# One row of heads 0, 2 and 4 fetched by SyncE from loaded byte offsets instead of by POOL's indirect gathers

## The chip, the cores and the metric

The kernel runs on one core of one Trainium2 chip. The metric is the device time of one execution in microseconds (us); lower is better. The kernel before takes 10689.28 us, the median of three runs (10684.57 to 10690.36). One core has five engines with an instruction queue each: PE (TensorE, matrix products), DVE (VectorE), ACT (ScalarE), POOL (GpSimd) and SP (SyncE). They wait for one another on semaphores only. In this kernel POOL issues the indirect gathers, and SP issues every other transfer.

## The reference

Four residual stages run over `x` (32 batches of 256 tokens of 128 values): a graph layer, a product-key attention over a large table, a second graph layer, and a slice-attention mixer. What matters here is the second. Each token has 8 heads; each head picks 16 of 16384 rows of a key table and a value table with softmax weights, and adds the weighted rows up:

```
q    = (x @ Wq_pk)...                        # two halves of a query per head
scores, idx = top_k(q . pk_keys, 16)         # for each half
final_scores, pk_idx = top_k(sums of pairs, 16)
final_indices = idx0 + 128 * idx1            # 16 rows for each token and head
w    = softmax(final_scores)
kv   = sum over the 16 rows of w * (keys_table[row], values_table[row])
```

The tokens then attend causally with these keys and values. In the kernel both tables lie side by side as `tables`, of 131072 rows of 256 floats (1 KB each): 32 batches x 256 tokens x 8 heads x 16 rows are 1,048,576 rows to fetch.

## The kernel before, in words

The 32 batches are software-pipelined. While the rows of batch b are gathered, PE, ACT and DVE also run `front(b+1)` (first graph layer, queries, the two top-k searches, which end in `fidx` and the copy to `idx_next`, L1091) and `back(b-1)` (the causal attention and the last two stages). On PE, ACT and DVE the three strands are interleaved by hand-written letters, `ORDER_PE`, `ORDER_ACT` and `ORDER_DVE`: each letter G, F or B takes the next piece of gather, front or back. An engine that waits in a G piece therefore also holds up the F and B pieces behind it.

The gathers of a batch are cut into 32 parts, numbered n = 0 to 31: two halves of 128 tokens (t), times 8 heads (h), times two parts of 8 rows. Part n writes slot n % 4 of `ring`. For each part

- POOL (L430, L434) waits until part n-4 has been added (semaphore `part_added`), and issues 8 indirect gathers. Each fetches one row of 1 KB for each of 128 tokens, at the indices in one column of `idx_cur`.
- ACT (L458, L461) waits until the 8 gathers have arrived and multiplies each of the 8 tiles by its weight, 8 ACTIVATE instructions.
- PE (L606, called from `gather`) adds the 8 tiles up with products by the identity matrix, 16 records in the trace for each part, and raises `part_added`.
- DVE (L981) saves the sum after two parts.

`handover` on DVE moves `idx_next` to `idx_cur` for each half (L974, semaphore `idx_ready`), once the last batch's half is scaled.

SP has little to do: in each batch it loads `xa`, `adja`, `mska` (L315, L316, L318) for the front of batch i+2, stores `res` (L330) and loads `adjc` (L326). Its queue is in order: a wait at its head holds all that is behind it.

Of the kernel before, what the change touches and what calls it, by code (L numbers as in the profile page):

```python
# [28 lines left out]
def build_program(nc, x, adj, nodemask, tables, w0T, b0, wqpk, keysT, wq, wo, w1, bt,  # L29
# [15 lines left out]
    PARTS = 2  # L45
    KP = K // PARTS
    RING = 4
    G = 64
    HD = 64
    DI = H * HD  # L50
# [8 lines left out]
    SCALE = float(D) ** -0.5  # L59
    NFRONT, NLOADS = 4, 22  # L60
    NPOOL = 22

    ctx = ExitStack()
    with ctx:
# [98 lines left out]
        cbm = sb("cbm", [P, G])  # L163
        Mp = sb("Mp", [P, H, G + 2])
        res = sb("res", [P, T, D])


        def place(buf, at, n):
# [42 lines left out]
        def v3(ap, a, b):  # L211
# [9 lines left out]

            f_loaded=48, f_xn=1, f_xnT_ps=1, f_xnT=1, f_hlin_ps=1, f_hs=1, f_adjT_ps=1, f_adjT=1,
            f_agg_ps=1, f_x1=1, f_x1n=1, f_x1nT_ps=1, f_x1nT=1, f_qp_ps=4, f_qp=4,
            f_sim_ps=4, f_sim=4, f_sim_used=2, f_fs=2, f_exp=2, f_weights=2, f_mid=1,

            idx_ready=2, part_scaled=PARTS * CH, part_added=PARTS * CH, chunk_saved=CH,

# [9 lines left out]
        )  # L237
        S = {name: ctx.enter_context(nc.semaphore(name)) for name in PER_BATCH}
        for name in ("w_front", "w_loaded", "s_pool", "s_act", "s_pe", "s_dve_a", "s_dve_w", "dve_step",
                     "pool_turn", "dve_turn", "pe_turn"):  # L240
            S[name] = ctx.enter_context(nc.semaphore(name))
        arrived = [ctx.enter_context(nc.semaphore(f"arrived{i}")) for i in range(RING)]
        block = ctx.enter_context(nc.Block())

# [62 lines left out]
        @block.sync  # L307
        def _(sp):
            def load_front(b):

                if after(b, 0):
                    sp.wait_ge(S["f_x1"], b)
                if after(b, 0):
                    sp.wait_ge(S["f_adjT_ps"], b)
                sp.dma_start(xa[:, :, :], x[b, :, :].rearrange("(t p) d -> p t d", p=P)).then_inc(S["f_loaded"], 16)  # L315
                sp.dma_start(adja[:, :, :],  # L316
                             adj[b, :, :].rearrange("(t p) d -> p t d", p=P)).then_inc(S["f_loaded"], 16)
                sp.dma_start(mska[:, :], nodemask[b, :, :]).then_inc(S["f_loaded"], 16)  # L318

            def load_back(b):  # L320

                if after(b, 0):
                    sp.wait_ge(S["c_adjT_ps"], b)
                if after(b, 0):
                    sp.wait_ge(S["c_xn2"], b)
                sp.dma_start(adjc[:, :, :], adj[b, :, :].rearrange("(t p) d -> p t d", p=P)).then_inc(S["c_adj"], 16)  # L326

            def store(b):
                sp.wait_ge(S["c_res"], b + 1)
                sp.dma_start(out[b, :, :].rearrange("(t p) d -> p t d", p=P), res[:, :, :]).then_inc(S["stored"], 16)  # L330


            load_front(0)
            front_loads = [(w0T_s[:, :], w0T), (b0_r, b0), (wqpk_s[:, :], wqpk), (keys_s[:, :, :], keysT)]
            for dst, src in front_loads:
                sp.dma_start(dst, src).then_inc(S["w_front"], 16)
            loads = [
                (wq_s[:, :], wq),
                (wo_s[:, :, :], wo.rearrange("(h p) n -> p h n", p=P)), (w1_s[:, :], w1),
                (wfx_s[:, :], wfxT), (in_s[:, :, :], inT.rearrange("(k p) n -> p k n", p=P)),  # L340
                (fcd_s[:, :, :], fcdT.rearrange("(k p) n -> p k n", p=P)),
                (hout_s[:, :, :], houtT.rearrange("(k p) n -> p k n", p=P)),
                (out_s[:, :, :], outT.rearrange("(k p) n -> p k n", p=P)),
                (bt_r, bt), (ob_r, outb), (bfx_r, bfx), (oT[0:1, 4, 0:G], bslice),
                (cw[:, :, :], convw), (cb[:, :], convb),
                (dtb_s[:, :], dtb.to_broadcast([P, H])), (roota[:, :], alog.to_broadcast([P, H])),
                (drep_s[:, :], drep), (nw_s[:, :], normw),
                (rtemp[:, :], temp.to_broadcast([P, H])),

                (oT[:, 0:4, 0:D], wx.rearrange("(k p) n -> p k n", p=P)), (sxn[:, 0:G], wsliceT),  # L350
                (sxn[:, G:G + KC], bx),
            ]
            for dst, src in loads:
                sp.dma_start(dst, src).then_inc(S["w_loaded"], 16)
            assert len(front_loads) == NFRONT and len(loads) == NLOADS
            load_front(1)
            load_back(0)
            load_front(2)
            with sp.Fori(1, NB - 2) as i:
                load_front(i + 2)  # L360
                store(i - 1)
                load_back(i)
            for i in (NB - 2, NB - 1):
                store(i - 1)
                load_back(i)
            store(NB - 1)
            sp.wait_ge(S["stored"], NB * 16)

            sp.wait_ge(S["pool_turn"], NB * (CH * PARTS + T))
            sp.wait_ge(S["dve_turn"], NB * T * 2)  # L370
            sp.wait_ge(S["pe_turn"], NB)


        @block.gpsimd
        def _(pool):
# [43 lines left out]
            def gather_batch(b):  # L419
                for j in range(CH):  # L420
                    t, h = divmod(j, H)
                    if h == 0:
                        pool.wait_ge(S["idx_ready"], b * 2 + (t + 1))
                        pool.sem_inc(S["pool_turn"], 1)
                    for part in range(PARTS):
                        n = PARTS * j + part
                        value = b * CH * PARTS + (n + 1 - RING)
                        if not (isinstance(value, int) and value <= 0):

                            pool.wait_ge(S["part_added"], value)  # L430
                        pool.sem_inc(S["pool_turn"], 1)  # L431
                        for k in range(KP):
                            s = h * K + part * KP + k
                            pool.indirect_dma_start(  # L434
                                out=ring[:, n % RING, k, :], out_offset=None, in_=tables,
                                in_offset=bass.IndirectOffsetOnAxis(ap=idx_cur[:, t, s:s + 1], axis=0),
                            ).then_inc(arrived[n % RING], 16)

# [6 lines left out]
        def _(act):  # L445
# [7 lines left out]
            def gather(b):  # L453
                for n in range(CH * PARTS):
                    t, h, part = n // (H * PARTS), n // PARTS % H, n % PARTS
                    act.wait_ge(S["idx_ready"], b * 2 + (t + 1))
                    full = 16 * KP
                    act.wait_ge(arrived[n % RING], b * (CH * PARTS // RING * full) + (n // RING + 1) * full)  # L458
                    for k in range(KP):
                        s = h * K + part * KP + k  # L460
                        last = act.activation(ring[:, n % RING, k, :], ring[:, n % RING, k, :], ACT.Copy,  # L461
                                              scale=w_cur[:, t, s:s + 1])
                    last.then_inc(S["part_scaled"], 1)
                    yield
# [139 lines left out]
        def _(pe):  # L604
# [20 lines left out]
            def gather(b):  # L625
                for n in range(CH * PARTS):
                    j = n // PARTS
                    value = b * CH + (j - 1)
                    if n % PARTS == 0 and not (isinstance(value, int) and value <= 0):
                        pe.wait_ge(S["chunk_saved"], value)  # L630
                    pe.wait_ge(S["part_scaled"], b * (PARTS * CH) + (n + 1))
                    for k in range(KP):
                        last = mm(bank[j % 2][:, 0:ROW], ident[:, :], ring[:, n % RING, k, :],
                                  n % PARTS == 0 and k == 0, n % PARTS == PARTS - 1 and k == KP - 1)
                    last.then_inc(S["part_added"], 1)
                    yield
# [238 lines left out]
        def _(dve):  # L875
# [108 lines left out]
            def front(b):  # L984
# [29 lines left out]
                for t in range(T):  # L1014
# [66 lines left out]
                    for h in range(H):  # L1081
                        yield
                        tt(hot[:, :, :], bc(fpf[:, h, :], NC), bm(iota_ps, K),  # L1083
                           ALU.is_equal).then_inc(S["dve_step"], step())
                        dve.wait_ge(S["dve_step"], steps())
                        tt(hot[:, :, :], hot[:, :, :], bm(cidx[:, h, :], K), ALU.mult).then_inc(S["dve_step"], step())  # L1086
                        dve.wait_ge(S["dve_step"], steps())
                        dve.tensor_reduce(out=fidx[:, h, :], in_=hot[:, :, :], axis=X,  # L1088
                                          op=ALU.add).then_inc(S["dve_step"], step())
                        dve.wait_ge(S["dve_step"], steps())  # L1090
                    copy(idx_next[:, t, :], fidx[:, :, :].rearrange("p a b -> p (a b)")).then_inc(S["f_sim_used"], 1)  # L1091
                    yield
                    dve.wait_ge(S["f_exp"], b * 2 + (t + 1))
# [256 lines left out]
```

## Time and profile before

| what | us |
|---|---|
| median of three runs | 10689.28 |
| the profiled execution's own time | 10689.41 |
| its span, first to last instruction | 10687.6 |
| POOL busy (74% of the span) | 7870.8 |
| PE busy (70%) | 7516.3 |
| DVE busy (56%) | 5989.9 |
| ACT busy (41%) | 4373.8 |

Busy time counts data instructions only. SP's instructions and those that issue transfers are not in it, so SP has no row in the table. A row of a timeline gives an instruction's start and duration, and in square brackets how long its engine was idle before it and what ended that. The engine name with a q (SPq, POOLq) stands for its instruction sequencer. The share of the chain of waits tells what the end of the program hung on, step by step, and "issue" is time in which an engine waited for nothing that the profile shows.

### The profile page before, as it was taken

To read this page: it belongs to the slowest core of one execution; us is meant where nothing else is said; L and a number is where in the kernel's file an instruction comes from. 1 tells how busy PE (TensorE), PEld (TensorE's weight loads), DVE (VectorE), ACT (ScalarE), POOL (GpSimd) and SP (SyncE) were. 2 spreads that over 40 slices of the span, in tenths; PEclk is the share of its full clock that TensorE was granted. 3 is DMA by queue.
4 is the path that set the end of the run, shared out by engine and by line. 5 is a ranking of instruction groups with operands and counts; after the bars stand their busy time and mean duration, and the time that the engine had idled before them with its cause. 6 is when DMAs were issued, how large, how long until landed. Compare 5 with 4: busy or idle time off the path is not lost.

```text
span 10687.6 us, 121439 instructions
## 1 busy us (share of the span) xinstructions
PE 7516.3 (70%) x35104; PEld 6138.8 (57%) x35104; DVE 5989.9 (56%) x23278; ACT 4373.8 (41%) x11010; POOL 7870.8 (74%) x8218
## 2 busy tenths in 40 slices
PE   4576777776667767677777777776677776777776
PEld 3465556655556655565655565555565555656554
DVE  5465555565555665555655555655555655556522
ACT  2344444444444444444444444444444444444441
POOL 5777777777777777777777777777777777777771
PEclk7788888888888888888877888878888888888886
DMA  3333333333333333333333333333333333333330
GB/s 102 106 107 105 108 108 106 107 106 106 108 107 107 107 107 106 107 106 107 107 105 107 106 108 107 106 105 108 107 107 107 106 107 107 108 107 104 105 106 22
DMA packets 439225, 1115.85 MB, mean 104 GB/s; under 512 B 139223, under 2 KB 174298, under 8 KB 438491
## 3 DMA queue, kind: packets, MB, share of 16 engines
q0 software_dynamic: 393216, 1074.27, 35.1%
q1 hardware_dynamic: 45274, 32.91, 1.0%
q8 instruction: 325, 5.32, 0.2%
q14 instruction: 410, 3.35, 0.1%
HBM read 1102.45 MB, written 4.19 MB: 104 GB/s over the span
## 4 chain that ended last, share of the span: by engine, by line
POOL 64%; issue 22%; PE 8%; ACT 2%; DVE 2%; DMA 1%; POOLq 0%; ACTq 0%; DVEq 0%
POOL ring L434 64%; PE bank L606 4%; PE wide L606 3%; ACT ring L461 2%; DMA ring<-in_tables,idx_cur 1%; PE wide L728 0%; POOLq L430 0%; ACT att L527 0%; ACT att L525 0%; DVE sim L1086 0%; DVE fidx L1088 0%; ACT att L451 0%; DVE sim L1083 0%; POOLq L431 0%; PE wide L803 0%
## 5 line engine op out<-in xcount | busy, mean ns | idle before, releaser
L434 POOL DMA_INDIRECT ring<-in_tables,idx_cur x8192 | 7864.8, 960 | 2594.2 <-issue 2560.9
L606 PE MATMUL bank<-ring,ident 128*128 128x256 f32 x16384 | 4690.1, 452 | 1544.4 <-ACT ring L461 1543.3
L461 ACT ACTIVATE ring<-ring,w_cur 128x256 f32<-128x256 f32 x8192 | 3375.1, 495 | 4490.1 <-DMA ring<-in_tables,idx_cur 4427.9
L606 PEld LDWEIGHTS bank<-ring,ident 128*128 128x128 f32 x16384 | 3728.4, 232 | 2402.7 <-ACT ring L461 1624.0
L981 DVE COPY kv_acc<-bank 128x256 f32<-128x256 f32 x512 | 215.5, 422 | 1291.4 <-PE bank L606 1275.1
L451 ACT ACTIVATE att<-wide 128x512 f32<-128x512 f32 (+2 forms) x384 | 231.4, 603 | 1056.9 <-PE wide L606 631.8
L1110 DVE TENSOR_TENSOR att<-wide,causal 128x384 f32<-128x384 f32 x256 | 130.9, 553 | 739.1 <-PE wide L606 735.4
L1086 DVE TENSOR_TENSOR sim<-sim,bank 128x800 f32<-128x800 f32 x512 | 505.3, 987 | 17.7
L1088 DVE TENSOR_REDUCE fidx<-sim 128x16 f32<-128x800 f32 x512 | 504.8, 986 | 17.7
L1083 DVE TENSOR_TENSOR sim<-fpf,bank 128x800 f32<-128x800 f32 x512 | 503.1, 983 | 9.1
L728 PE MATMUL wide<-ident,att 128*128 128x128 f32 x768 | 131.1, 317 | 516.4 <-DVE att L1127 516.4
L606 PE MATMUL wide<-att,in_s 128*128 128x64 f32 (+1 forms) x2560 | 469.7, 381 | 22.4 <-ACT qT L451 22.4
L606 PEld LDWEIGHTS wide<-att,in_s 128*128 128x128 f32 (+1 forms) x2560 | 460.5, 291 | 35.1 <-ACT qT L451 30.3
L728 PEld LDWEIGHTS wide<-ident,att 128*128 128x128 f32 x768 | 103.9, 162 | 542.8 <-DVE att L1127 536.4
L1131 DVE COPY oT<-wide 128x512 f32<-128x512 f32 x128 | 87.9, 687 | 532.4 <-PE wide L606 532.4
L606 PE MATMUL wide<-att,kv_c 128*128 128x128 f32 x1536 | 246.3, 321 | 192.9 <-ACT qp L451 161.4
L606 PE MATMUL wide<-att 128*128 128x128 f32 x256 | 65.4, 436 | 441.4 <-ACT att L548 441.4
L606 PEld LDWEIGHTS wide<-att,kv_c 128*128 128x128 f32 x1536 | 224.5, 228 | 219.2 <-ACT qp L451 173.4
L1123 DVE RECIPROCAL rsc<-rsc 128x4 f32<-128x4 f32 x128 | 22.5, 176 | 565.8 <-ACT att L527 564.8
L606 PEld LDWEIGHTS wide<-att 128*128 128x128 f32 x256 | 56.3, 324 | 453.8 <-ACT att L548 453.8
L1027 DVE FIND_INDEX8 ti<-tv,sim 128x8 uint32<-128x128 f32 x1024 | 290.9, 284 | 0.0
L1150 DVE TENSOR_SCALAR att<-att 128x256 f32<-128x256 f32 x32 | 12.2, 381 | 481.4 <-ACT att L550 481.4
(250 smaller groups left out, 9096.3 us busy)
## 6 DMA issues: line engine op xcount, KB each, us to landing
ring<-in_tables,idx_cur POOLq DMA_INDIRECT x8192
adja<-in_adj SPq DMA_DIRECT2D x32, 256.0 KB
adjc<-in_adj SPq DMA_DIRECT2D x32, 256.0 KB, 4.2
xa<-in_x SPq DMA_DIRECT2D x32, 128.0 KB
out_x<-res SPq DMA_DIRECT2D x32, 128.0 KB, 2.8
in_s<-in_inT SPq DMA_DIRECT2D x1, 2336.0 KB
fcd_s<-in_fcdT SPq DMA_DIRECT2D x1, 1024.0 KB
hout_s<-in_houtT SPq DMA_DIRECT2D x1, 1024.0 KB
```

The costliest lines, as they stand in the source:

```text
L434: pool.indirect_dma_start(out=ring[:, n % RING, k, :], out_offset=None, in_=tables, in_offset=bass.IndirectOffsetOnAxis(ap=idx_cur[:, t, s ...
L451: return act.activation(dst, src, ACT.Copy)
L461: last = act.activation(ring[:, n % RING, k, :], ring[:, n % RING, k, :], ACT.Copy, scale=w_cur[:, t, s:s + 1])
L606: return pe.matmul(out_, lhsT, rhs, start=start, stop=stop)
L728: last = pe.transpose(pmn[:, e, s * P:(s + 1) * P], sm[:, e, s, :], ident[:, :])
L981: copy(kv_acc[:, t, h, :], bank[j % 2][:, 0:ROW]).then_inc(S["chunk_saved"], 1)
L1027: dve.max_index(ti[:, r, 0:8], tv[:, r, 0:8], sim[:, r, :]).then_inc(S["dve_step"], step())
L1083: tt(hot[:, :, :], bc(fpf[:, h, :], NC), bm(iota_ps, K), ALU.is_equal).then_inc(S["dve_step"], step())
L1086: tt(hot[:, :, :], hot[:, :, :], bm(cidx[:, h, :], K), ALU.mult).then_inc(S["dve_step"], step())
L1088: dve.tensor_reduce(out=fidx[:, h, :], in_=hot[:, :, :], axis=X, op=ALU.add).then_inc(S["dve_step"], step())
L1110: tt(sm[:, e, :, :], v3(pmn[:, e, :], 3, P), causal[:, :, :], ALU.add).then_inc(S["dve_step"], step())
L1131: copy(oT[:, 2 * g:2 * g + 2, :], v3(pk, 2, N)).then_inc(S["c_oT"], 1)
```

## The change

In each half t of 128 tokens, the last of the 16 rows (`FAR_K` = 15) of heads 0, 2 and 4 is taken from POOL. Its part is n = 2h + 1 within the half: parts 1, 5, 9, 17, 21 and 25 of a batch have 7 gathers, the others 8. POOL issues 250 gathers in a batch, before 256.

The rows go to a buffer of their own, `far`, with 4 slots. For each batch and half DVE writes the three columns of byte offsets (`fidx` times 1024) to `far_idx`. SP stores them to DRAM, waits, and loads them back into one partition of `rows` as a line of 384 numbers, and waits again (`far_lines`). Then for each of the three groups (`far_rows`) it waits for the slot, and 8 times over it loads 16 numbers of the line into 16 of its registers (`sp.load`, TENSOR_LOAD in the order below) and issues 16 transfers of one row of 1 KB, each at the offset in one register. A group is 128 transfers, a batch 768, the kernel 24576. ACT scales the far tile as the eighth of its part after a wait for both halves of the group, and PE adds it in the place of the eighth ring tile. ACT and PE have as many instructions as before. SP's other loads and its store are placed between the groups.

```diff
+    FAR_H = (0, 2, 4)
+    FAR_K = K - 1
+    NFAR = len(FAR_H)
+    FAR_SLOT = (0, 1, 2, 3, 1, 2)
+    FAR_REGS = 16
...
+            def far_lines(b, t):
+
+                sp.wait_ge(S["far_ready"], b * T + t + 1)
+                sp.dma_start(far_dram[t, :, :], far_idx[:, t, :]).then_inc(S["far_out"], 16)
+                sp.wait_ge(S["far_out"], b * 32 + 16 * (t + 1))
+                sp.dma_start(far_line[t], far_dram[t, :, :].rearrange("p g -> (p g)").unsqueeze(0)).then_inc(S["far_in"], 16)
+                sp.wait_ge(S["far_in"], b * 32 + 16 * (t + 1))
+                sp.sem_inc(S["far_turn"], 1)
+
+            def far_rows(b, t, g):
+
+                at = t * NFAR + g
+                line = far_line[t].rearrange("o (p g) -> o g p", g=NFAR)
+                slot, n = FAR_SLOT[at], max((m for m in range(at) if FAR_SLOT[m] == FAR_SLOT[at]), default=None)
+                if n is not None:
+                    sp.wait_ge(S["part_added"], b * (PARTS * CH) + FAR_N[n] + 1)
+                elif after(b, 0):
+                    n = max(m for m in range(T * NFAR) if FAR_SLOT[m] == FAR_SLOT[at])
+                    sp.wait_ge(S["part_added"], b * (PARTS * CH) + FAR_N[n] + 1 - PARTS * CH)
+                sp.sem_inc(S["far_turn"], 1)
+                for p in range(0, P, FAR_REGS):
+                    fetched = len(far_groups)
+                    far_groups.append((at, p))
+                    with ExitStack() as regs:
+                        far_at = [regs.enter_context(sp.register(f"far{fetched}_{k}")) for k in range(FAR_REGS)]
+                        sp.load(far_at, line[:, g, p:p + FAR_REGS])
+                        for k in range(FAR_REGS):
+                            v = sp.snap(far_at[k], donate=True, min_val=0, max_val=(H * NKV - 1) * ROW * 4)
+                            sp.dma_start(far[p + k:p + k + 1, slot, :].bitcast(mybir.dt.uint8),
+                                         table_bytes[bass.ds(v, ROW * 4)].unsqueeze(0)
+                                         ).then_inc(far_arrived[at][p // (P // 2)], 16)
+
+            def fetch(b):
+
+                far_lines(b, 0)
+                far_rows(b, 0, 0)
+                if after(b, 0):
+                    load_back(b - 1) if not isinstance(b, int) or b > 1 else None
+                far_rows(b, 0, 1)
+                far_rows(b, 0, 2)
+                far_lines(b, 1)
+                if after(b, 1):
+                    store(b - 2)
+                far_rows(b, 1, 0)
+                if not isinstance(b, int) or b + 2 < NB:
+                    load_front(b + 2)
+                far_rows(b, 1, 1)
+                far_rows(b, 1, 2)
...
-                        for k in range(KP):
+                        for k in range(near_rows(n)):
...
-                    act.wait_ge(arrived[n % RING], b * (CH * PARTS // RING * full) + (n // RING + 1) * full)
-                    for k in range(KP):
+                    act.wait_ge(arrived[n % RING], b * NEAR[n % RING] + near_before(n))
+                    for k in range(near_rows(n)):
...
+                    g = far_of(n)
+                    if g is not None:
+                        s = h * K + FAR_K
+                        for half in range(2):
+                            act.wait_ge(far_arrived[g][half], (b + 1) * (16 * P // 2))
+                        last = act.activation(far[:, FAR_SLOT[g], :], far[:, FAR_SLOT[g], :], ACT.Copy,
+                                              scale=w_cur[:, t, s:s + 1])
...
+                    if after(b, 0):
+                        dve.wait_ge(S["far_out"], b * 32 - 32 + 16 * (t + 1))
+                    ts(far_idx[:, t, :], fidx[:, FAR_H[0]:FAR_H[-1] + 1:FAR_H[1] - FAR_H[0], FAR_K], float(ROW * 4), None,
+                       ALU.mult).then_inc(S["far_ready"], 1)
```

SP's queue in the loop, as it stands before: line, instruction, destination and source, shape, and in brackets the semaphores waited for.

```order
39 L315 ISA [waits f_adjT_ps,f_x1]
40 L315 DMA xa<-in_x 128x2x128
41 L316 ISA
42 L316 DMA adja<-in_adj 128x2x256
43 L318 ISA
44 L318 DMA mska<-in_nodemask 128x2
45 L330 ISA [waits c_res]
46 L330 DMA out_x<-res 128x2x128
47 L326 ISA [waits c_xn2,c_adjT_ps]
48 L326 DMA adjc<-in_adj 128x2x256
```

SP's queue in the loop of the changed kernel, from the last loads and rows of one group over the offsets of the second half to the first rows of the next group (L389 is the register load, L392 the transfer of a row).

```order
297 L389 TENSOR_LOAD rows
298 L392 DMA far<-in_tables 1x1024 x16
299 L366 REGISTER_ALU
300 L367 DMA far_dram<-far_idx 128x3 [waits far_ready]
301 L368 REGISTER_ALU
302 L369 DMA rows<-far_dram 1x384 [waits far_out]
303 L359 ISA [waits far_in,c_res]
304 L359 DMA out_x<-res 128x2x128
305 L382 REGISTER_ALU
306 L389 TENSOR_LOAD rows [waits part_added]
307 L392 DMA far<-in_tables 1x1024 x16
```

Five transfers in a batch have become 5 + 4 + 768, with 48 register loads between them, all in one queue.

ACT's queue in the changed kernel, at two parts in the middle of a batch, where before each part was one waiting ACTIVATE and seven more on `ring`:

```order
66 L542 ACTIVATE ring<-ring,w_cur 128x256 [waits arrived0,idx_ready]
67 L542 ACTIVATE ring<-ring,w_cur 128x256 x7
68 L542 ACTIVATE ring<-ring,w_cur 128x256 [waits arrived1,idx_ready]
69 L542 ACTIVATE ring<-ring,w_cur 128x256 x6
70 L549 ACTIVATE far<-far,w_cur 128x256 [waits far_arrived3_1,far_arrived3_0]
71 L542 ACTIVATE ring<-ring,w_cur 128x256 [waits arrived2,idx_ready]
```

In the second of them the eighth tile comes from `far`, and ACT stands at it until SP's rows are there; everything behind it in ACT's queue stands too.

## Rows read from the trace of the kernel before

**Rows 1.** The page: busy times, DMA queues, chain of waits, costliest group, landings.

```profile
PE 7516.3 (70%) x35104; PEld 6138.8 (57%) x35104; DVE 5989.9 (56%) x23278; ACT 4373.8 (41%) x11010; POOL 7870.8 (74%) x8218
...
q0 software_dynamic: 393216, 1074.27, 35.1%
q1 hardware_dynamic: 45274, 32.91, 1.0%
...
POOL 64%; issue 22%; PE 8%; ACT 2%; DVE 2%; DMA 1%; POOLq 0%; ACTq 0%; DVEq 0%
...
L434 POOL DMA_INDIRECT ring<-in_tables,idx_cur x8192 | 7864.8, 960 | 2594.2 <-issue 2560.9
...
adjc<-in_adj SPq DMA_DIRECT2D x32, 256.0 KB, 4.2
...
out_x<-res SPq DMA_DIRECT2D x32, 128.0 KB, 2.8
```

**Rows 2.** All gathers, L434: duration min/median/max in ns, first and last start, idle before.

```profile
L434 POOL DMA_INDIRECT ring<-in_tables,idx_cur x8192: 940/946/2719, 94.1 to 10466.3; - x200
...
  issue: 2560.9, 8125
  PE bank L606: 33.3, 67
```

**Rows 3.** Chain of waits, last gather of part 23 to first of part 28: start, us, what.

```profile
4547.01 2.71 DMA ring<-in_tables,idx_cur
...
4549.80 3.31 ACT ring L461 x8
...
4553.15 6.50 PE bank L606 x16
4559.65 4.93 PE wide L606 x32
...
4567.16 17.03 PE wide L606 x96
4584.19 6.32 PE bank L606 x16
...
4591.31 0.94 POOL ring L434
```

**Rows 4.** Who waited for whom, SP's queue: us in total, times, longest.

```profile
SPq L330 <- DVE res L1290: 9209.5, 32, 322.3
```

**Rows 5.** Timeline of SP's queue in the loop: start, us, instruction.

```profile
4359.07 0.37 SPq L315 DMA_DIRECT2D xa<-in_x  x1
4359.63 0.37 SPq L316 DMA_DIRECT2D adja<-in_adj  x1
4360.19 0.34 SPq L318 DMA_DIRECT2D mska<-in_nodemask  x1
```

**Rows 6.** Line L316, SP's instructions by kind: ns min/median/max, starts.

```profile
L316 SPq FUSED_REGOPS  x29: 37/37/37, 472.2 to 9548.0; - x29
L316 SPq MOVE adja<-in_adj x29: 29/29/29, 472.3 to 9548.0; - x29
```

**Rows 7.** Timeline of SP's queue at the start, transfers of one partition among them.

```profile
17.35 0.25 SPq L354 DMA_DIRECT2D rows<-in_bfx  x1
17.64 0.25 SPq L354 DMA_DIRECT2D oT<-in_bslice  x1
17.93 0.36 SPq L354 DMA_DIRECT2D cw<-in_convw  x1
18.34 0.43 SPq L354 DMA_DIRECT2D cb<-in_convb  x1
```

**Rows 8.** Timeline of DVE: the casts that end the top-k search of each half.

```profile
4323.71 0.23 DVE L1091 CAST idx_next<-fidx 128x128 uint32<-128x128 f32 x1
...
4518.86 0.23 DVE L1091 CAST idx_next<-fidx 128x128 uint32<-128x128 f32 x1
...
4649.56 0.23 DVE L1091 CAST idx_next<-fidx 128x128 uint32<-128x128 f32 x1
```

More of the change, by code:

```diff
@@ L61, in build_program, with far_of, near_rows, near_before @@
     NPOOL = 22
+    def far_of(n):
+        t, h, part = n // (H * PARTS), n // PARTS % H, n % PARTS
+        return t * NFAR + FAR_H.index(h) if h in FAR_H and part == FAR_K // KP else None
+    def near_rows(n):
+        return KP if far_of(n) is None else KP - 1
+    def near_before(n):
+        return 16 * sum(near_rows(m) for m in range(n + 1) if m % RING == n % RING)
+    NEAR = [near_before(CH * PARTS - RING + i) for i in range(RING)]
+    FAR_N = [n for n in range(CH * PARTS) if far_of(n) is not None]
     ctx = ExitStack()
@@ L165, in build_program @@
         res = sb("res", [P, T, D])
+        far = sb("far", [P, 4, ROW])
+        far_idx = sb("far_idx", [P, T, NFAR], i32)
+        far_line = [rows[16 + t:17 + t, 0:P * NFAR].bitcast(i32) for t in range(T)]
+        far_dram = nc.dram_tensor("far_dram", [T, P, NFAR], i32, kind="Internal").ap()
+        table_bytes = tables.rearrange("a b -> (a b)").bitcast(mybir.dt.uint8)
         def place(buf, at, n):
@@ L223, in build_program @@
             f_agg_ps=1, f_x1=1, f_x1n=1, f_x1nT_ps=1, f_x1nT=1, f_qp_ps=4, f_qp=4,
-            f_sim_ps=4, f_sim=4, f_sim_used=2, f_fs=2, f_exp=2, f_weights=2, f_mid=1,
+            f_sim_ps=4, f_sim=4, f_sim_used=2, f_fs=2, f_exp=2, f_weights=2, f_mid=1, far_ready=2, far_out=32, far_in=32,
             idx_ready=2, part_scaled=PARTS * CH, part_added=PARTS * CH, chunk_saved=CH,
@@ L239, in build_program @@
         for name in ("w_front", "w_loaded", "s_pool", "s_act", "s_pe", "s_dve_a", "s_dve_w", "dve_step",
-                     "pool_turn", "dve_turn", "pe_turn"):
+                     "pool_turn", "dve_turn", "pe_turn", "far_turn"):
             S[name] = ctx.enter_context(nc.semaphore(name))
+        far_arrived = [[ctx.enter_context(nc.semaphore(f"far_arrived{g}_{half}")) for half in range(2)]
+                       for g in range(T * NFAR)]
         arrived = [ctx.enter_context(nc.semaphore(f"arrived{i}")) for i in range(RING)]
@@ L330, in store @@
                 sp.dma_start(out[b, :, :].rearrange("(t p) d -> p t d", p=P), res[:, :, :]).then_inc(S["stored"], 16)
+            far_groups = []
+            def far_lines(b, t):
[5 more added lines that the diff above has]
+                sp.sem_inc(S["far_turn"], 1)
@@ L357, in _ @@
             load_back(0)
[L358 to L365, printed above, removed]
+            fetch(0)
+            fetch(1)
+            with sp.Fori(2, NB - 2) as i:
+                fetch(i)
+            fetch(NB - 2)
+            fetch(NB - 1)
+            load_back(NB - 1)
+            store(NB - 2)
             store(NB - 1)
@@ L371, in _ @@
             sp.wait_ge(S["pe_turn"], NB)
+            sp.wait_ge(S["far_turn"], NB * T * (NFAR + 1))
         @block.gpsimd
@@ L456, in gather @@
                     act.wait_ge(S["idx_ready"], b * 2 + (t + 1))
-                    full = 16 * KP
-                    act.wait_ge(arrived[n % RING], b * (CH * PARTS // RING * full) + (n // RING + 1) * full)
-                    for k in range(KP):
+                    act.wait_ge(arrived[n % RING], b * NEAR[n % RING] + near_before(n))
+                    for k in range(near_rows(n)):
                         s = h * K + part * KP + k
                         last = act.activation(ring[:, n % RING, k, :], ring[:, n % RING, k, :], ACT.Copy,
+                                              scale=w_cur[:, t, s:s + 1])
[5 more added lines that the diff above has]
+                        last = act.activation(far[:, FAR_SLOT[g], :], far[:, FAR_SLOT[g], :], ACT.Copy,
                                               scale=w_cur[:, t, s:s + 1])
@@ L631, in gather @@
                     pe.wait_ge(S["part_scaled"], b * (PARTS * CH) + (n + 1))
+                    g = far_of(n)
                     for k in range(KP):
-                        last = mm(bank[j % 2][:, 0:ROW], ident[:, :], ring[:, n % RING, k, :],
+                        row = ring[:, n % RING, k, :] if k < near_rows(n) else far[:, FAR_SLOT[g], :]
+                        last = mm(bank[j % 2][:, 0:ROW], ident[:, :], row,
                                   n % PARTS == 0 and k == 0, n % PARTS == PARTS - 1 and k == KP - 1)
```

## The prediction

> **What bounds the kernel now.** I read the page first: POOL is the busiest engine (74%), and the chain of waits lies on POOL for 64% and on "issue" for 22% [rows 1]. "Issue" is POOL's too: of its idle time before gathers, 2560.9 us in 8125 places ended with "issue" and only 33.3 us in 67 places with PE [rows 2]. So POOL goes from gather to gather with nothing to wait for. 8192 gathers start between 94.1 and 10466.3 us [rows 2]: 10372.2 / 8191 = 1.266 us each, 256 x 1.266 = 324.2 us a batch. What stands around them is 94 us before the first and 221 us after the last.
>
> Next the chain at the one place in a batch where it leaves POOL [rows 3]. The last gather of part 23 starts at 4547.01; it lands, ACT scales, PE adds part 23, does 24 us of other matrix work that is due by its order, and adds part 24, until 4590.51. Part 28, which needs part 24's slot, starts at 4591.31. POOL's own way there is 33 steps of 1.266, 41.8 us; PE's way is 44.3 us here, where POOL idled 3 us, and mostly hardly longer than POOL's, since such waits are 67 in 1024 parts and 33 us in all [rows 2]. The two ways tie, and a gather saved between parts 24 and 27 saves nothing.
>
> Last, SP's queue: 9209.5 us of waiting for `res` alone [rows 4]. SP is nearly empty.
>
> **What it removes.** Six gathers a batch. Those of parts 1, 5, 9, 17 and 21 lie before part 23 and shift PE's way too, 5 x 1.266 = 6.3 us. That of part 25 lies in the tie and counts nothing. 32 x 6.33 = 203 us. Without the tie it would be 32 x 7.6 = 243 us. ACT and PE scale and add as many tiles as before. DVE gains two small operations a batch, of the size of the cast of 0.23 us [rows 8], in an engine 56% busy [rows 1], off the chain: nothing; uncovered, 15 us. The batch would take 324.2 - 6.3 = 317.9 us, if SP keeps up.
>
> **What it adds to SP.** 768 transfers of a row, 48 register loads, 4 transfers with waits, in order, for each batch.
>
> - A row. Two transfers of one partition that follow each other take 0.25 us each, one of 128 partitions behind them 0.36, and 128 behind 128 partitions 0.43 [rows 7]. So one partition costs 0.25 of its own. These had a fixed address. A transfer at an address in a register has a MOVE of 0.029 us ahead of it, each of the 29 times [rows 6]. Between two transfers in the loop (start to start 0.56, the first 0.37 long, so 0.19 [rows 5]) stand a register operation of 0.037, the MOVE, and three gaps: (0.19 - 0.066) / 3 = 0.041 each. A row here is MOVE, gap, transfer, gap: 0.029 + 0.25 + 2 x 0.041 = 0.36 us. The register address itself lengthens nothing: 0.34 for 128 partitions [rows 5] against 0.36 fixed [rows 7]. Ends: 0.29 without a MOVE (the step from 17.35 to 17.64), 0.34 + 0.11 = 0.45 if a row takes as long as `mska`. I take 0.36: 768 x 0.36 = 276.5 us (223 to 346).
> - A register load. The trace has none. From below: one MOVE with its gaps, 0.06 us. From above: a memory's whole round trip, of which the shortest landing is 2.8 us [rows 1]. The nearest row is the MOVE, one register written: 16 of them, 16 x 0.06 = 1.0 us. I take 1.0: 48 us (3 to 134).
> - The offsets. Twice a batch a store, a wait until it has landed, a load, a wait: 4 x 2.8 us [rows 1] = 11.2; the five old transfers at 0.56 and six slot waits: 4. Together 15 us.
>
> Sum: 276.5 + 48 + 15 = 339.5 us a batch, over the 317.9 that POOL needs and over the 324.2 of now. SP becomes the bound. Its waits add little: the offsets for half 0 of the next batch are ready 195 us after those of half 1 of this one, and the latter 131 us later again [rows 8], so SP, running behind, finds them ready, and its slots too, since parts are added long before.
>
> Who stands behind a late row: ACT waits at the far tile; behind that are all its front and back pieces, then PE, then `part_added`, and POOL after four parts. Nothing hides it.
>
> The two ends: SP cannot begin before the first offsets, at about 94 us, and after the last group (part 25 of batch 31) comes what follows part 25 now: its last gather is 48 before the last, at 10466.3 - 60.8 = 10405.5, lands at 10408, and the end is 280 us later. Time = 94 + 32 x 339.5 + 280 = 11,238 us of span; the profiled execution's time is 1.8 us over its span and 0.1 from the median, so 11,240.
>
> The load is the term that decides. [...]
>
> **The rivals.**
>
> SP keeps up (not slower). With a load of at most 0.55 us, or a row at 0.29 and a load under 1.6, SP needs under 318 us, and POOL bounds again. For it: the row price has an end at 0.29, and nothing in the trace prices a load. Against: all margins must fall together. Its time is 10,689 - 203 and the start, where SP has no lead: it delivers part 25's group of batch 0 at about 94 + 318 = 412 us at the latest, where the gathers of part 25 landed at 94 + 208 x 1.266 + 3 = 360: up to 50 us late, 30 on the middle. 10,520; without the tie and the start, 10,445.
>
> The loads are dear (slower still). Sixteen registers are sixteen reads, each as dear as the cheapest transfer of 0.25 us: 4 us a load, 276.5 + 192 + 15 = 483.5, 374 + 32 x 483.5 = 15,850 us. For it: a load waits for data, a MOVE doesn't. Against: a read need not be as dear as a transfer's issue. [...]
>
> The rows crowd one DMA engine (slower). The 45,274 packets of the hardware queue [rows 1] come out exactly if a one-partition transfer is one data packet and one completion: 32 x (1152 + 80) + 5504 data and 336 completions of the 21 wide weight loads + 5 x 2 for the five narrow ones. So a row is on one engine. The gathers take 35.1% of each engine [rows 1], 0.44 us in 1.266. If a row must wait out a gather's packets each time, 0.44 + 0.05 = 0.49 us a row: 376 + 63 = 439, 374 + 32 x 439 = 14,420 us. Against: the two queues together would fill that engine to about half, and the queue holds many. [...]
>
> SP just meets the batch: between 10,670 and 10,710, loads near 0.65 us.
>
> **How the numbers follow.** Forecast, SP bounds with loads of 0.7 to 2.8 us: 0.54. SP keeps up: 0.28. Tie: 0.04. Dear loads: 0.10. One engine: 0.04. A measurement of this kernel can tell 0.2%, 21 us. Faster is the second case, 0.28; the same is the tie, 0.04; slower the rest, 0.68. The time is the forecast's, 11,240. Its own range goes from 10,710 to the upper end of the load, 374 + 32 x 425.9 = 14,000. The range reaches down over the case in which SP keeps up, 10,440, and up to 14,000; it leaves out the dear loads and the one engine, 0.14.
>
> **What would show it.** Right: SP's timeline without gaps, rows at 0.36 us start to start, a load of about 1 us, ACT's idle time ended at the far tile, POOL's idle ended by PE bank at many parts, the gathers' spacing 11,240 / 8000 and more, POOL's share of the chain gone to SP. Wrong: SP waiting in each batch for `part_added` or for offsets, POOL still at 1.266 with "issue" ahead of it. A load over 2.8 us breaks the term, not the mechanism; a row over 0.45 us would point to the DMA engine.

## The result, and the profile after

The changed kernel takes 14641.97 us, the median of four runs (14627.31 to 14654.04), against 10689.46 us: 1.370 times as long, 95% interval 1.368 to 1.372. It is slower, as forecast, and slower than the forecast and its range: 11,240 us, 10,440 to 14,000.

The page of the changed kernel: busy times, DMA queues, the chain of waits by engine and by line, and the costliest groups of POOL and ACT (line numbers are those of the changed kernel: L389 is SP's register load, L392 the transfer of a row, L516 the gather, L542 and L549 ACT's scaling of ring and far tiles).

```profile
PE 7268.3 (50%) x35104; PEld 5989.4 (41%) x35104; DVE 5991.9 (41%) x23342; ACT 4360.7 (30%) x11010; POOL 7681.8 (52%) x8026
...
q0 software_dynamic: 384000, 1049.09, 24.2%
q1 hardware_dynamic: 103770, 58.38, 1.4%
...
SPq 82%; issue 13%; DMA 2%; PE 1%; DVE 1%; ACT 0%; POOL 0%; POOLq 0%; DVEq 0%; ACTq 0%
SPq L392 44%; SPq L389 38%; DMA rows<-far_dram 1%; DMA far_dram<-far_idx 1%; PE wide L694 1%; PE bank L694 0%; SPq L359 0%; SPq L355 0%; SPq L344 0%; SPq L345 0%; SPq L347 0%; DVE sim L1176 0%; DVE fidx L1178 0%; DVE sim L1173 0%; ACT att L533 0%
...
L516 POOL DMA_INDIRECT ring<-in_tables,idx_cur x8000 | 7675.8, 959 | 6750.1 <-PE bank L694 4308.7
...
L549 ACT ACTIVATE far<-far,w_cur 128x256 f32<-128x256 f32 x192 | 97.5, 508 | 6763.7 <-DMA far<-in_tables 6763.7
```

Where POOL held 64% of the chain, SP's sequencer now holds 82% [rows 1]. A gather lasts as long as it did (mean 959 ns, before 960 [rows 1]); POOL's idle time, which ended with PE for 33 us [rows 2], ends with PE for 4308.7 us. At the root of it stands ACT, idle 6763.7 us until far rows arrive, 35 us at each of 192 far tiles.

The two lines of SP that hold the chain, in the changed kernel: kind, count, ns min/median/max, starts.

```profile
L389 SPq TENSOR_LOAD <-rows x1536: 3527/3628/3832, 96.0 to 14382.7; - x192
```

```profile
L392 SPq MOVE far<-in_tables x24576: 29/29/38, 99.6 to 14391.2; - x200
L392 SPq DMA_DIRECT2D far<-in_tables x24576: 227/228/350, 99.7 to 14391.3; - x200
```

And the chain itself, from one register load to the next (start, us, what):

```profile
6999.01 3.62 SPq L389
7002.73 0.26 SPq L392
7003.09 0.23 SPq L392
7003.41 0.23 SPq L392
...
7007.59 0.23 SPq L392
7007.86 3.62 SPq L389
```

Sixteen rows follow each other at 0.32 us from start to start (the first is 0.36 from the second), and then SP stands for 3.6 us to load 16 registers. The step from load to load is 8.85 us in this piece. What SP waited for, in the changed kernel (us in total, times, longest):

```profile
SPq L359 <- DVE res L1384: 257.4, 2, 217.8
SPq L371 <- DMA rows<-far_dram: 142.0, 64, 2.7
SPq L369 <- DMA far_dram<-far_idx: 121.7, 64, 3.7
SPq L367 <- DVE far_idx L1183: 64.3, 1, 64.3
```

Of 9209.5 us of waiting for `res` [rows 4], 257.4 are left, in two places. These two and the 64.3 us for the first offsets stand at the start and the end of the program. Between 100 and 14,300 us SP waits for nothing that another engine makes, but for its own two transfers of the offsets, 4.1 us a half. A batch takes 447.6 us from SP's first load to the next batch's. The step from row to row inside a group of sixteen is 0.322 us in the median and 0.332 in the mean, as some steps take 0.36 us and a few 0.64; with 0.27 from the last row to the next load, the rows take 48 x (15 x 0.332 + 0.27) = 252 us. The loads with the gap behind them take 48 x (3.63 + 0.10) = 179.0, and 17 us are left for the offsets, the five old transfers and the other pauses.

### The profile page after: what moved, and what is told of

Same layout as the page of the kernel before. It is cut to its first block, busy times and chain, and to the rows that moved or that the text cites. A ratio compares the mean times of both kernels' runs of the same rounds, so it can differ in the third digit from the quotient of the medians.

```text
span 14652.2 us, 172962 instructions
## 1 busy us (share of the span) xinstructions
PE 7268.3 (50%) x35104; PEld 5989.4 (41%) x35104; DVE 5991.9 (41%) x23342; ACT 4360.7 (30%) x11010; POOL 7681.8 (52%) x8026
## 3 DMA queue, kind: packets, MB, share of 16 engines
q1 hardware_dynamic: 103770, 58.38, 1.4%
## 4 chain that ended last, share of the span: by engine, by line
SPq 82%; issue 13%; DMA 2%; PE 1%; DVE 1%; ACT 0%; POOL 0%; POOLq 0%; DVEq 0%; ACTq 0%
SPq L392 44%; SPq L389 38%; DMA rows<-far_dram 1%; DMA far_dram<-far_idx 1%; PE wide L694 1%; PE bank L694 0%; SPq L359 0%; SPq L355 0%; SPq L344 0%; SPq L345 0%; SPq L347 0%; DVE sim L1176 0%; DVE fidx L1178 0%; DVE sim L1173 0%; ACT att L533 0%
## 5 line engine op out<-in xcount | busy, mean ns | idle before, releaser
L516 POOL DMA_INDIRECT ring<-in_tables,idx_cur x8000 | 7675.8, 959 | 6750.1 <-PE bank L694 4308.7
L694 PE MATMUL bank<-ring,ident 128*128 128x256 f32 x16000 | 4337.2, 433 | 4775.5 <-ACT far L549 4369.8
L694 PEld LDWEIGHTS bank<-ring,ident 128*128 128x128 f32 x16000 | 3477.0, 222 | 5492.1 <-ACT far L549 4430.2
L542 ACT ACTIVATE ring<-ring,w_cur 128x256 f32<-128x256 f32 x8000 | 3285.5, 497 | 997.4 <-DMA ring<-in_tables,idx_cur 929.6
L549 ACT ACTIVATE far<-far,w_cur 128x256 f32<-128x256 f32 x192 | 97.5, 508 | 6763.7 <-DMA far<-in_tables 6763.7
L694 PE MATMUL wide<-att,in_s 128*128 128x64 f32 (+1 forms) x2560 | 435.1, 361 | 22.4 <-ACT qT L533 22.4
L694 PEld LDWEIGHTS wide<-att,in_s 128*128 128x128 f32 (+1 forms) x2560 | 426.4, 272 | 34.9 <-ACT qT L533 30.3
L1118 DVE MATCH_REPLACE8 sim<-tv,sim 128x128 f32<-128x128 f32 x1024 | 281.9, 275 | 0.0
```

What stands on the lines that cost most here:

```text
L516: pool.indirect_dma_start(out=ring[:, n % RING, k, :], out_offset=None, in_=tables, in_offset=bass.IndirectOffsetOnAxis(ap=idx_cur[:, t, s ...
L694: return pe.matmul(out_, lhsT, rhs, start=start, stop=stop)
L1118: dve.match_replace(sim[:, r, :], tv[:, r, 0:8], sim[:, r, :], LOWEST).then_inc(S["dve_step"], step())
```

## The experiments

All were run against the kernel before on the same chip, which took 10685.17 us beside four of them (one load a group, four registers, no far rows, two heads) and 10699.91 us beside the others (registers from DRAM, part 25, part 21, two heads from batch 1 on). Ratios are to it.

**Fewer register loads, the same transfers.**

```diff
-                for p in range(0, P, FAR_REGS):
...
-                        sp.load(far_at, line[:, g, p:p + FAR_REGS])
...
+                    sp.load(far_at, line[:, g, 0:FAR_REGS])
+                    v_at = [sp.snap(r, donate=True, min_val=0, max_val=(H * NKV - 1) * ROW * 4) for r in far_at]
+                    for p in range(0, P, FAR_REGS):
```

> The changed kernel with 6 register loads in a batch for 48: each group of 128 rows loads its 16 registers once and issues every row from them 8 times over. So the rows fetched are not the right ones for seven eighths of the tokens; transfers, bytes and waits are as many as before. Theory L (the register loads make SP the bound): SP's batch shrinks from 447.6 us by 42 x 3.73 = 157 us to 291 us, under the 318 that POOL needs, so POOL bounds again and the time is 10,490 to 10,530 us. Rival R (the rows themselves crowd SP's queue or one DMA engine): rows slow down once they follow each other without a pause, 0.42 us or more a row, and the time stays over 11,000 us.

Measured: 10532.95 us, 0.9854 (0.9837 to 0.9870). Its register loads, its rows, who waited for these rows, and what POOL waited for:

```profile
L388 SPq TENSOR_LOAD <-rows x192: 3527/3543/3982, 97.4 to 10136.3; - x192
```

```profile
L393 SPq DMA_DIRECT2D far<-in_tables x24576: 227/228/347, 101.1 to 10181.8; - x200
```

```profile
  ACT far L550: 61.9, 4
```

```profile
POOL ring L517 <- issue: 2489.6, 7884, 86.1
POOL ring L517 <- PE bank L695: 134.1, 116, 12.8
```

All 24576 transfers are there and take 0.228 us each, as with pauses between them, at a median step of 0.322 us. ACT waits for far rows in 4 places, where it waited in 192. With 192 loads for 1536 POOL is the bound again, and the time is that of the prediction's case in which SP keeps up (10,520). That settles two things: the loads alone carry SP over POOL's time, and the rows crowd neither SP's queue nor a DMA engine. Rival R falls.

**Four registers a load.**

```diff
-    FAR_REGS = 16
+    FAR_REGS = 4
```

> The changed kernel with FAR_REGS = 4: 192 loads of 4 registers in a batch for 48 of 16. If a load costs by the register (3.63 / 16 = 0.227 us each, 0.9 us for four), the register time is the same and only the 144 further gaps of 0.1 us come on top: 462 us a batch, 15,100 us. [...] If a load costs 3.6 us whatever it brings: 980 us a batch, over 31,000 us.

Measured: 16516.92 us, one run. The load:

```profile
L389 SPq TENSOR_LOAD <-rows x6144: 1044/1144/1382, 96.2 to 16251.8; - x199
```

4 registers take 1.144 us and 16 take 3.628: (3.628 - 1.144) / 12 = 0.207 us a register, and 1.144 - 4 x 0.207 = 0.316 us beside them, if the cost is a straight line between the two sizes that were run. The load lies 0.24 us above the theory of a cost by the register (1.144 us for 0.9, in all 16,517 for 15,100) and far under that of a cost of 3.6 us whatever it brings (over 31,000): mostly by the register, with a fixed part of about 0.32 us on that line. 144 more loads a batch cost 144 x (0.316 + 0.10) = 60 us; the batch grew by (16517 - 14642) / 32 = 59 us.

**The registers from DRAM.**

```diff
-                sp.dma_start(far_line[t], far_dram[t, :, :].rearrange("p g -> (p g)").unsqueeze(0)).then_inc(S["far_in"], 16)
-                sp.wait_ge(S["far_in"], b * 32 + 16 * (t + 1))
...
-                line = far_line[t].rearrange("o (p g) -> o g p", g=NFAR)
+                line = far_dram[t, :, :].rearrange("(o p) g -> o g p", o=1)
```

> The changed kernel, its registers loaded straight from the offsets in DRAM, without the copy back to SBUF and the wait for it (some 2.8 us twice a batch). Theory A (a load costs a fixed 0.32 us and 0.207 us a register wherever the data lie): 14,640 less 32 x 5.6, 14,460 us, the load at 3.6 us. Theory B (it is a read of the source for each register, and DRAM is farther): a load of 5 us or more, over 16,000 us. Theory C (SBUF is the slow one): a load under 2.5 us, under 13,000 us.

Measured: 19290.21 us, one run. The load:

```profile
L387 SPq TENSOR_LOAD <-far_dram x1536: 6239/6796/8170, 93.9 to 19015.9; - x192
```

Theory B: 6.8 us for 16 registers, against 3.63 from SBUF. The time depends on where the numbers lie, so at least a large part of a load goes into reading the source. The 3.17 us more, 48 times a batch, are 152 us; the batch grew by 145 us, about 152 less the second copy and its wait (2.2 us a half).

Two other causes of the long load can be looked at in these traces. One is the traffic of the rows. But the first load of the changed kernel, before any row was asked for, took as long as the later ones (its chain; start, us, what):

```profile
95.99 3.57 SPq L389
```

The other is the layout: the 16 numbers of a load lie 12 bytes apart. In the kernel with two heads, further down, they lie 8 apart, and its load takes 3.628 us too. Whether 16 adjacent numbers load faster no run shows.

**No far rows at all.**

```diff
-            fetch(0)
-            fetch(1)
-            with sp.Fori(2, NB - 2) as i:
-                fetch(i)
...
+            load_front(2)
+            with sp.Fori(1, NB - 2) as i:
+                load_front(i + 2)
+                store(i - 1)
+                load_back(i)
...
-                        for half in range(2):
-                            act.wait_ge(far_arrived[g][half], (b + 1) * (16 * P // 2))
```

> The changed kernel without SP's part: no far rows and no offsets are fetched, SP's queue is that of the kernel before, and the far tile is scaled and added as it lies (zeros), so six rows in 256 are missing from the sums. It shows what POOL's six fewer gathers are worth when nothing takes their place. Theory T (the tie of POOL's and PE's ways between parts 24 and 27): five gathers count, 6.33 us a batch, 10,689 - 203 = 10,486 us. Rival N (no tie): all six count, 7.6 us a batch, 10,446 us. Rival B (another cycle bounds right under POOL's): less than 100 us gained.

Measured: 10498.88 us, 0.9825 (0.9808 to 0.9841): 186 us less. POOL's waits in it:

```profile
POOL ring L516 <- issue: 2491.1, 7901, 84.6
POOL ring L516 <- PE bank L692: 98.9, 99, 4.4
```

This is the most that the change could have brought: 1.75%. The interval goes from 170 to 205 us. The 243 us of six full gathers lie outside it, the 203 us of five just inside. POOL's waits for PE rise from 33.3 us in 67 places [rows 2] to 98.9 in 99; 192 gathers x 1.266 = 243 us saved, 66 us more waited, 177 us left. Most of these places are the usual pause of 0.30 us between two gathers. The longer ones all stand at the first gather of part 28: 5 of 14.4 us together before, 27 of 76.9 us together now. One of the 27:

```profile
4512.14 0.94 POOL L516 DMA_INDIRECT ring<-in_tables,idx_cur  x1 [1.72 <-PE bank L692]
```

So it is the place of the tie that takes back what is missing, as Theory T says, and it takes back more than one gather a batch: 62 us, where 32 gathers are 40. Theory N falls.

**One gather fewer, in part 25 or in part 21.** Both without far rows; `far_of` names one part alone.

```diff
-        return t * NFAR + FAR_H.index(h) if h in FAR_H and part == FAR_K // KP else None
+        return t * NFAR + FAR_H.index(h) if n == 25 else None
```

> No far rows are fetched; POOL gathers 7 rows in part 25 alone and 8 in all others, and the eighth tile of part 25 is zeros, so one row in 256 is missing from the sums. Theory T (the tie: PE's way from part 23 to part 24's slot is as long as POOL's, so a gather saved between them is waited out at part 28): no change, 10,685 us within 10. Rival N (no tie): 32 x 1.266 = 40 us less, 10,645 us.

> As the kernel with the short part 25, but the short part is 21, ahead of part 23; one row in 256 is missing from the sums. Both theories: 32 x 1.266 = 40 us less than the kernel before, 10,645 us. If it gains nothing either, another cycle than POOL's holds the batch, and the gain of the kernel without far rows is not told by counting gathers.

Measured: part 25, 10690.05 us, 0.9991 (0.9982 to 1.0000), 10 us less (0 to 19); part 21, 10670.31 us, 0.9971 (0.9960 to 0.9982), 30 us less. POOL's wait for PE with part 25 short:

```profile
POOL ring L516 <- PE bank L692: 62.6, 71, 4.4
```

and with part 21 short:

```profile
POOL ring L516 <- PE bank L692: 36.3, 71, 2.8
```

A gather saved in part 25 is mostly waited out: 29 us of its 40 are found again in POOL's wait. One saved in part 21 is not: its wait stays near the 33 us of before, and the 40 us lie inside the interval of its gain (19 to 43). The tie is real, though not complete.

**Two heads.**

```diff
-    FAR_H = (0, 2, 4)
+    FAR_H = (0, 2)
...
-    FAR_SLOT = (0, 1, 2, 3, 1, 2)
+    FAR_SLOT = (0, 1, 2, 3)
```

> The changed kernel with heads 0 and 2 only: four groups of rows in a batch, each with a slot of its own, POOL issues 252 gathers. Theory L: SP's batch is 512 x 0.322 + 32 x 3.73 + about 17 = 301 us, under POOL's 319; POOL bounds, four gathers saved before part 23 are 5.06 us a batch, and the time is 10,689 - 162 = 10,527 us, 10 to 30 more for the start, where SP has no lead: 10,550 us. Rival R (rows crowd SP's queue or a DMA engine, or their landing holds ACT): 10,689 us or more.

Measured: 10608.70 us, 0.9927 (0.9911 to 0.9944): faster, by 76 us for the 135 forecast. By the first gathers of the batches, batch 0 lasts 395 us and the others 319.4 on average, where before they last 322 and 324.3. So each later batch gains what was forecast (4.9 us for 5.06), 152 us in all, and the first gives 73 us of it back, where 10 to 30 were expected. SP's timeline in batch 0 (merged rows of one line; register loads are not shown):

```profile
94.89 0.24 SPq L369 DMA_DIRECT2D rows<-far_dram  x1
101.83 140.10 SPq L392 DMA_DIRECT2D far<-in_tables  x256
252.91 0.37 SPq L367 DMA_DIRECT2D far_dram<-far_idx  x1
256.86 0.24 SPq L369 DMA_DIRECT2D rows<-far_dram  x1
263.59 68.00 SPq L392 DMA_DIRECT2D far<-in_tables  x128
...
337.23 68.04 SPq L392 DMA_DIRECT2D far<-in_tables  x128
```

The first row leaves at 101.8 us, after the first offsets, and the last group, for part 21, is issued by 405 us. The gathers of part 21 can be over by 94 + 172 x 1.266 = 312 us, so that group is some 90 us late. Later batches start with the offsets while the batch ahead is still gathered, so SP has a lead there.

**Two heads, from batch 1 on.**

```diff
-            fetch(0)
+            load_front(2)
             fetch(1)
...
-                        for k in range(near_rows(n)):
+                        for k in range(near_rows(n) if after(b, 0) else KP):
...
-                    g = far_of(n)
+                    g = far_of(n) if after(b, 0) else None
```

> Heads 0 and 2 from SyncE as in the kernel with two heads, but from batch 1 on; in batch 0 POOL gathers all 256 rows. Theory S (the kernel with two heads lost some 70 us in its first batch, 395 us long against 319.3, because SP starts its 301 us of fetching only with the first offsets): the first batch is back at about 324 us, the others stay at 319.3, and the time is 10,685 - 31 x 4.9 = 10,533 us. Rival (the loss comes from elsewhere, as from the loads that now stand behind far rows): 10,600 us as before.

Measured: 10553.29 us, 0.9862 (0.9847 to 0.9878): 147 us less than the kernel before, 152 expected. Its chain of waits and its gathers:

```profile
POOL 63%; issue 22%; PE 9%; ACT 2%; DVE 2%; DMA 1%; POOLq 0%; ACTq 0%; DVEq 0%
...
L514 POOL DMA_INDIRECT ring<-in_tables,idx_cur x8068 | 7760.7, 962 | 2562.1 <-issue 2523.1
```

```profile
POOL ring L514 <- PE bank L694: 38.9, 75, 3.1
```

The chain reads as before the change [rows 1], on 124 gathers fewer. POOL waits for PE 38.9 us, where the kernel with two heads from the start waits 116.0 (its row):

```profile
  PE bank L692: 116.0, 77
```

This version computes all of the reference and is faster than both kernels: 1.4% under the one before.

## Why the prediction was wrong

**The bound.** The step from POOL to SP held: SP's queue holds 82% of the chain, ACT stands at the far tile, POOL at `part_added`. The sum over one queue and "94 + 32 batches + 280" held too: with the measured 447.6 us a batch it gives 14,697, against a span of 14,652.

**The register load.** This step of the prediction failed, and it alone takes the time out of the range. I took 1.0 us, from the only row on registers, the MOVE [rows 6], and put the upper end at 2.8 us, the shortest landing on the page [rows 1], as an estimate of one whole round trip. The load takes 3.63 us, outside both ends. The MOVE is no measure of it: 24576 of them take 29 ns in the median and 38 at most, while the time of a load depends on the memory that it reads (3.63 us from SBUF, 6.80 from DRAM) and grows almost with the number of registers: 16 cost 3.17 times as much as 4 (3.628 and 1.144 us). So a price for one round trip did not cover it. By the register the loads of 16 come to 3.628 / 16 = 0.227 us from SBUF and 6.796 / 16 = 0.42 us from DRAM. The upper end belonged at the price of sixteen reads, not of one. I had that as a rival ("the loads are dear", 4 us, 15,850 us, chance 0.10). The runs bear it out as far as the time goes: most of it goes by the register, and a load waits for its data, 3.63 or 6.80 us by where they lie, where the MOVE takes 29 ns. Whether a load makes sixteen separate reads they do not show, and its price of 0.25 us, taken from a transfer's issue, is near by luck. It should have been weighed against the 1.0 us instead of being left out of the range. By the time alone the rival of one crowded DMA engine (14,420 us) was nearer, and that is chance, as the kernel with one load a group shows. 48 x (3.73 - 1.0) = 131 us a batch are 4192 us, more than the whole miss of 3402; the rows, 24 us a batch less than forecast, made it smaller.

**The row.** I took 0.36 us; it is 0.322 in the median: 0.029 for the MOVE, which is there for every row as forecast, 0.228 for the transfer instead of 0.25, and two gaps of 0.03 instead of 0.04. That a row costs SP no more with its address in a register was right (0.228 us against 0.25 at a fixed address [rows 7]). The forecast had 276.5 us a batch for the rows, measured are 252.

**The offsets and the rest.** 15 us forecast, 17 left over by the measured batch.

**One packet for each row.** The hardware queue's packets come out again: 45,274 [rows 1] + 24576 x 2 + 64 x (128 + 16) for the stored offsets + 64 x 2 for the loaded lines = 103,770, as the page says. The trace has them singly too: between 7003 and 7017 us the queue moved 30 packets of 1024 bytes and 30 of 4 bytes. So each row is one packet of 1024 bytes and one of 4, which I take for its completion. A data packet of 1 KB took 0.046 us in the median, far less than the 0.322 us from row to row. The rival that the rows crowd one engine falls by that, and with the kernel that issues them almost without pauses (0.228 us a transfer, 0.322 from row to row, as here), and that has three rows issued, from 101.06 us to 102.10, before the first packet of one moves. That all rows take the same engine was its assumption; which engine a row takes no view shows.

**What POOL gains.** Forecast 203 us with the tie, 243 without. Measured without any far rows: 186 us. The prediction took 67 places [rows 2] for waits for PE; 62 of them are the usual pause of 0.30 us, and only 5 are real waits, so in 27 of 32 batches POOL's way was the longer one, by little. The tie is there, shown by the two kernels with one short part. That it would take back one gather and no more was not right to the last: from batch to batch POOL gained 5.4 us instead of 6.3. Most of the missing 0.9 us is waited out at the same place: POOL's longer waits at part 28 grew by 62 us without far rows and by 34 us with part 25 short alone. So the gathers saved ahead of part 23 did not shift PE's way by their full length either. Which of PE's instructions holds it there is open.

**The start.** 30 us, at most 50, were named for the case in which SP keeps up. With one load a group the first batch takes 343.1 us, without far rows 314.1: 29 us, as forecast (though the gathers up to part 25 are 202 by then, not the 208 of the prediction's sum). With two heads, whose SP time of 301 us just fits, the first batch loses 73 us to the one before the change.

## What to carry to other kernels

Before work is moved to an idle queue, price every instruction of it, and for one that the trace does not show take as the upper end the case in which its parts are done one by one; a range that stopped at one landing, 2.8 us, was no bound for a load of sixteen, 3.63 us. Fill such a queue only to what the bounding engine leaves it (here 4 groups of rows at 71 us in 319, not 6), and give it its lead by starting it one batch late. A saving on the bounding engine counts only ahead of the place where the next engine's way begins; read that place from the chain before counting instructions.

## What the runs showed of the hardware

- A load of SP's registers from SBUF takes 1.144 us for 4 and 3.628 us for 16; from DRAM 6.796 us for 16 (medians; the numbers lie 12 bytes apart).
- A transfer of one 1 KB row at an address in a register takes SP 0.228 us, and 0.322 us from start to start with its MOVE (medians); over 24576 of them the transfer took 0.227 to 0.350 us, with register loads between them or without.
- TensorE's mean granted clock fell from 0.812 to 0.716 (the trace's clock records are all 0.5 or 1.0, 530 of each before, 404 of each in the changed kernel), while PE was busy for a smaller share of the time: 48% of one batch, before 71%. The first row is the changed kernel, the second the one before (stretch, us, then busy us and instructions of PE, PEld, DVE, ACT and POOL, granted clock, DMA share, GB/s).

```profile
5000.00:5447.60 447.60, 214.34 (x1096) 176.65 (x1096) 186.80 (x729) 136.05 (x344) 239.78 (x250) 0.73 0.26 78
```

```profile
5000.00:5324.20 324.20, 230.54 (x1099) 189.12 (x1098) 186.70 (x727) 136.14 (x344) 246.22 (x257) 0.84 0.37 107
```

It does not show in the time here: PE holds 1% of the chain, and waits for ACT at the far tiles for 4369.8 us.
